# Two layers of attention and feed-forward: layer 1's attention by pairs of tiles, select products over 128 rows

## The diff under test

In layer 1's attention the tiles of a unit are taken two at a time. The order on TensorE was, for each tile: its items, its transposes, the products with V of the tile two earlier. It becomes, for each pair: its items, the products with V of the pair before, the transposes of both tiles. The items have new places, and ScalarE and VectorE follow the same order. In the feed-forward and the last stage, select and bias products that read 10 to 74 rows now read all 128, with the other rows set to zero; the down projection's table tile is copied in two parts.

```diff
     def scores_at(u):
-        if not one:
-            return ((0, 2, 4, 6), (0, 1, 3, 4))[u % 2]
         if u in (UNITS // 2, UNITS):
-            return 0, 1, 2, 3
+            return 0, 0, 1, 1
         if u == UNITS - 3:
             return 0, 0, 1, 1
-        return ((1, 3, 5, 6), (0, 1, 3, 5))[u % 2]
+        return ((1, 2, 3, 3), (0, 1, 2, 2))[u % 2]
...
+    SOON = ("S", "W", "VT")
     def steps(u, has_next):
         v = u + AHEAD
-        out = [[] for _ in range(KBS[u % 2])]
+        out = [[] for _ in range(KBS[u % 2] // 2)]
         if v < UNITS or has_next:
             for b, t in zip((3, 2, 1, 0), scores_at(u)):
                 out[t].append(("S", v, b))
+        if u == UNITS - 2 and has_next:
+            out[0].append(("VT", 0))
+        if u in (UNITS // 2, UNITS):
+            for c, t in enumerate((2, 2, 3, 3)):
+                out[t].append(("W", (4 if u == UNITS else 0) + c))
+        if u == UNITS - 3 and has_next:
+            out[1].append(("K", GH))
         j = (u + 3) // 2
...
+        if u % 2 and (j < GH or has_next):
+            out[2 if u == UNITS - 3 else 1].append(("Q", j))
+        if u == UNITS:
             out[0].append(("V", 0))
-            out[3].append(("V", 1))
+            out[1].append(("V", 1))
...
# ScalarE
+                    for pair, its in enumerate(steps(u, has_next)):
+                        if pair == 1 and u:
+                            high_out(g, place, u - 1)
+                        for kb in (2 * pair, 2 * pair + 1):
+                            n, c = first_tile[u] + kb, tile_col(u, kb)
+                            act.wait_ge(turned, g * TURN + (n + 1))
+                            act.wait_ge(pv_done, g * TURN + (n + 1))
+                            act.activation(pt_h[:, n % 4, c:HALF], tbank[n % 2][:, c:HALF], ACT.Copy).then_inc(pt_hi, 1)
...
# VectorE
+                        if pair == 1 and u:
+                            low_out(g, u - 1)
                         for it in its:
-                            if it[0] == "S":
+                            if it[0] in SOON:
                                 item(g, place, it, g * HIS + his)
+                        for kb in (2 * pair, 2 * pair + 1):
...
# TensorE
-                    for kb, its in enumerate(steps(u, has_next)):
+                    for pair, its in enumerate(steps(u, has_next)):
                         for it in its:
                             item(g, place, it)
...
-                        if kb >= LAG:
-                            times_v(g, place, u, kb - LAG)
-                        elif u:
-                            times_v(g, place, u - 1, KBS[(u - 1) % 2] + kb - LAG)
+                        for kb in (2 * pair, 2 * pair + 1):
+                            if kb >= LAG:
+                                times_v(g, place, u, kb - LAG)
+                            elif u:
+                                times_v(g, place, u - 1, KBS[(u - 1) % 2] + kb - LAG)
+                        for kb in (2 * pair, 2 * pair + 1):
...
+                            for b in range(c // P, 4):
+                                t = pe.transpose(tbank[n % 2][:, b * P:(b + 1) * P],
+                                                 block_of(u, b)[:, kb * P:(kb + 1) * P], ident[:, :])
+                            t.then_inc(turned, 1)
...
# feed-forward of layer 0, gate and up
-                            pe.matmul(zo, zero_gu[0:64 + GD, (2 * c + i) * P:(2 * c + i + 1) * P], sel_gu[0:64 + GD, :, cols], start=True, stop=True)
-                            mm = pe.matmul(so, hot[0:32 + GD, :], sel_gu[0:32 + GD, :, cols], start=True, stop=True)
+                            pe.matmul(zo, zero_gu[:, rows], sel_gu[:, :, cols], start=True, stop=True)
+                            mm = pe.matmul(so, hot_gu[:, rows], sel_gu[:, :, cols], start=True, stop=True)
...
# and down
-                        pe.matmul(zero_bank[0:F, :], hot[64:64 + GD, :], sel_dn[64:64 + GD, :], start=True, stop=True)
-                        mm = pe.matmul(scale_bank[0:F, :], hot[0:32 + GD, :], sel_dn[0:32 + GD, :], start=True, stop=True)
+                        pe.matmul(zero_bank[0:F, :], zero_tile[:, par, 0:F], sel_dn[:, :], start=True, stop=True)
+                        mm = pe.matmul(scale_bank[0:F, :], hot_tile[:, par, 0:F], sel_dn[:, :], start=True, stop=True)
...
# last stage
-        bias_parts, one_h = sb("bias_parts", [33, D], F32R), sb("one_h", [33, P], F32R)
+        bias_parts, one_h = sb("bias_parts", [P, D], F32R), sb("one_h", [P, P], F32R)
```

More of the change, by code:

```diff
@@ L924, in scores_at @@
     def scores_at(u):
-        if not one:
-            return ((0, 2, 4, 6), (0, 1, 3, 4))[u % 2]
         if u in (UNITS // 2, UNITS):
-            return 0, 1, 2, 3
+            return 0, 0, 1, 1
         if u == UNITS - 3:
             return 0, 0, 1, 1
-        return ((1, 3, 5, 6), (0, 1, 3, 5))[u % 2]
-    INVERT_AT = (0, 0) if one else (2, 1)
+        return ((1, 2, 3, 3), (0, 1, 2, 2))[u % 2]
     NORM_AHEAD = 1
-    LONG = ("K", "Q", "W", "VT")
+    SOON = ("S", "W", "VT")
     def steps(u, has_next):
         v = u + AHEAD
-        out = [[] for _ in range(KBS[u % 2])]
+        out = [[] for _ in range(KBS[u % 2] // 2)]
         if v < UNITS or has_next:
@@ L944, in steps @@
                 out[t].append(("S", v, b))
-        j = (u + 3) // 2
[L946 to L952, removed]
-            out[0].append(("V", 0))
-            out[3].append(("V", 1))
[L955 to L962, removed]
+        if u == UNITS - 2 and has_next:
[5 more added lines that the diff above has]
+            out[1].append(("K", GH))
+        j = (u + 3) // 2
+        if u % 2 and (j < GH or has_next):
+            out[2 if u == UNITS - 3 else 1].append(("Q", j))
+        if u == UNITS:
+            out[0].append(("V", 0))
+            out[1].append(("V", 1))
         return out
@@ L973, in schedule @@
     def schedule(has_next):
-        return [it for u in units_of(has_next) for tile in steps(u, has_next) for it in tile] + tail(has_next)
+        return [it for u in units_of(has_next) for pair in steps(u, has_next) for it in pair] + tail(has_next)
     start = [("K", 0), ("VT", 0), ("Q", 0), ("V", 0), ("V", 1), ("Q", 1)] if one else []
@@ L978, in attention @@
     first = list(start)
-    start += [it for u in range(2) for tile in steps(u, True) for it in tile]
+    start += [it for u in range(2) for pair in steps(u, True) for it in pair]
     N0, N = len(start), len(schedule(True))
@@ L1292, in unit @@
                 def unit(g, place, has_next, u):
-                    late = []
-                    for kb, its in enumerate(steps(u, has_next)):
-                        if any(it[0] in LONG for it in its):
-                            for it in late:
-                                item(g, place, it)
[L1298 to L1309, removed]
+                    for pair, its in enumerate(steps(u, has_next)):
[6 more added lines that the diff above has]
+                            act.activation(pt_h[:, n % 4, c:HALF], tbank[n % 2][:, c:HALF], ACT.Copy).then_inc(pt_hi, 1)
+                        for it in its:
+                            if it[0] in ("K", "Q", "V"):
+                                item(g, place, it)
+                        for it in its:
+                            if it[0] == "S":
+                                item(g, place, it)
                 def turn(g, place, has_next):
@@ L1392, in unit @@
                 def unit(g, place, has_next, u, his):
-                    for kb, its in enumerate(steps(u, has_next)):
+                    for pair, its in enumerate(steps(u, has_next)):
+                        if pair == 1 and u:
+                            low_out(g, u - 1)
                         for it in its:
-                            if it[0] == "S":
+                            if it[0] in SOON:
                                 item(g, place, it, g * HIS + his)
[L1398 to L1403, removed]
+                        for kb in (2 * pair, 2 * pair + 1):
+                            n, c = first_tile[u] + kb, tile_col(u, kb)
+                            dve.wait_ge(pt_hi, g * TURN + (n + 1))
+                            dve.tensor_tensor(pt_l[:, n % 4, c:HALF], tbank[n % 2][:, c:HALF],
+                                              pt_h[:, n % 4, c:HALF].bitcast(F32), ALU.subtract).then_inc(pt_lo, 1)
                         v = u + NORM_AHEAD
-                        if kb == INVERT_AT[u % 2] and (v < UNITS or has_next):
+                        if pair == 0 and (v < UNITS or has_next):
                             invert(g, v)
                         for it in its:
-                            if it[0] != "S":
+                            if it[0] not in SOON:
                                 item(g, place, it, g * HIS + his)
-                                his += it[0] in ("K", "Q", "V")
+                                his += 1
                     return his
@@ L1530, in unit @@
```

(54 more changed lines are left out.)

## The computation

```python
# layer 0, feed-forward: 4-bit weights with a scale and a zero for each group of 128 rows
w_gu = scales_gu[g_idx] * (nibbles(qweight_gu) - (nibbles(qzeros_gu)[g_idx] + 1))
inter = x @ w_gu
gate, up = inter[..., :1376], inter[..., 1376:]
h = silu(gate) * up
out = h @ dequant(qweight_down, qzeros_down, scales_down, g_idx_down)

# layer 1, attention: 32 query heads, 8 key/value heads, head size 128
q = (x @ w_q).reshape(B, S, 8, 4, 128);  k, v = x @ w_k, x @ w_v
scores = einsum('bqhgd,bkhd->bhgqk', q, k) * 128 ** -0.5
probs = softmax(where(causal, scores, -inf))
attn = einsum('bhgqk,bkhd->bqhgd', probs, v).reshape(B, S, 32 * 128) @ w_o
# each sublayer: x = x + layernorm(sublayer(layernorm(x)))
```

## Where the time went without the edit

| what | value |
|---|---|
| time, median of 3 | 1841.6 us (1840.37 to 1841.87) |
| profiled execution: its own time | 1840.78 us |
| its span | 1839.1 us |
| mean granted TensorE clock | 0.967 of full |
| PE busy in the span | 1684.2 us (92%) |
| DVE, ACT, POOL busy | 1057.1, 801.9, 654.2 us |
| feed-forward, 552 to 598 us: PE, DVE, ACT busy | 46.00, 23.74, 10.37 us of 46, clock 1.00 |
| attention, 1196 to 1242 us: PE, DVE, ACT busy | 43.96, 23.95, 18.48 us of 46, clock 1.00 |

### Its profile

How to read it: one execution, slowest core, us unless ns; L and a number is a source line. 1 busy time by engine, 2 the same in 40 slices (tenths; PEclk the granted TensorE clock), 3 DMA queues, 4 the chain that set the end, 5 groups by cost and what they waited for, 6 DMA issues and landing times. The chain is left out here.

```text
span 1839.1 us, 28187 instructions
## 1 busy us (share of the span) xinstructions
PE 1684.2 (92%) x8926; PEld 1318.7 (72%) x8926; DVE 1057.1 (57%) x2342; ACT 801.9 (44%) x1784; POOL 654.2 (36%) x642
## 2 busy tenths in 40 slices
PE   4979999967999957999999999999999999999876
PEld 3845555455777735788888888888888888888765
DVE  3576777476555573545555645555646555455583
ACT  3137777743222232544434534534444444344433
POOL 3023212143333322534433533532543534444352
PEclk9979999988999978999999999999999999999988
DMA  3631111022112022000000000000000010000011
GB/s 116 143 58 43 31 27 20 2 87 81 41 46 76 0 66 79 7 24 30 23 6 29 23 6 29 23 6 29 23 21 14 23 34 6 23 11 12 1 47 46
DMA packets 64143, 64.66 MB, mean 35 GB/s; under 512 B 6739, under 2 KB 43345, under 8 KB 64060
## 3 DMA queue, kind: packets, MB, share of 16 engines
q1 hardware_dynamic: 64078, 63.85, 12.9%
HBM read 51.71 MB, written 11.69 MB: 34 GB/s over the span
## 5 line engine op out<-in xcount | busy, mean ns | idle before, releaser
L1191 POOL TENSOR_TENSOR a_probs<-a_probs,a_rinv 128x128 f32<-128x128 f32 (+7 forms) x256 | 285.6, 1147 | 597.4 <-DVE a_rinv L1383 597.4
L1400 DVE TENSOR_TENSOR a_pt_l<-bank,a_pt_h 128x256 fp32r<-128x256 f32 (+1 forms) x448 | 220.0, 499 | 387.0 <-ACT a_pt_h L1302 381.0
L1302 ACT ACTIVATE a_pt_h<-bank 128x256 fp32r<-128x256 f32 (+1 forms) x448 | 199.1, 445 | 537.2 <-PE bank L1540 535.9
L1344 DVE CUSTOM_DVE_ANT_0 a_probs<-slot,mask 128x1024 f32<-128x1024 f32 (+7 forms) x256 | 192.0, 753 | 57.4 <-PE slot L392 53.9
L1540 PE MATMUL bank<-ident,a_probs 128*128 128x128 f32 x1152 | 204.4, 278 | 16.1 <-DVE a_pt_l L1400 8.9
L841 DVE CUSTOM_DVE_ANT_0 a_junk<-slot,mask 128x128 f32<-128x128 f32 (+7 forms) x256 | 181.1, 752 | 57.8 <-PE slot L863 56.3
L1265 ACT ACTIVATE a_probs<-a_probs,a_low 128x1024 f32<-128x1024 f32 (+7 forms) x256 | 197.8, 777 | 19.2 <-DVE a_low L1344 15.9
L825 ACT ACTIVATE a_pt<-bank 128x512 f32<-128x512 f32 (+3 forms) x384 | 161.3, 499 | 55.5 <-PE bank L890 53.0
L1540 PEld LDWEIGHTS bank<-ident,a_probs 128*128 128x128 f32 x1152 | 142.4, 141 | 56.3 <-DVE a_pt_l L1400 23.4
L392 PE MATMUL bank<-a_pt_h,a_vh 128*128 128x256 f32 (+1 forms) x448 | 177.9, 397 | 0.0
L392 PE MATMUL slot<-a_kh,a_qh 128*128 128x512 f32 (+3 forms) x384 | 133.8, 348 | 12.8 <-DVE a_vt L1356 5.5
(11 more groups left out here) (313 smaller groups left out, 3658.5 us busy)
## 6 DMA issues: line engine op xcount, KB each, us to landing
wq_raw<-in_L_attn_w_q SPq DMA_DIRECT2D x32, 256.0 KB, 6.3
a_wo_raw<-in_L_attn_w_o SPq DMA_DIRECT2D x32, 256.0 KB
f_raw<-in_L_ffn_qweight_gu SPq DMA_DIRECT2D x80, 64.0 KB, 2.2
a_q_stack<-q_parts SPq DMA_DIRECT2D x30, 128.0 KB
f_raw<-in_L_ffn_qweight_down SPq DMA_DIRECT2D x10, 256.0 KB, 3.1
q_first<-q_parts SPq DMA_DIRECT2D x18, 128.0 KB, 4.5
acc<-in_L_attn_resid SPq DMA_DIRECT2D x2, 1024.0 KB
q_parts<-p_rh SPq DMA_DIRECT2D x8, 256.0 KB, 3.8
```

Source lines behind the costliest of these rows:

```text
L1191: pool.tensor_tensor(block_of(u, b), block_of(u, b), rinv[:, u % NB, b:b + 1].to_broadcast([P, width(u, b)]), ALU.mult).then_inc(norm_done, 1)
L1302: act.activation(pt_h[:, n % 4, c:HALF], tbank[n % 2][:, c:HALF], ACT.Copy).then_inc(pt_hi, 1)
L1344: dve.tensor_tensor_reduce(block_of(u, b), slot_of(n)[:, 0:w], mask[:, T - w:T], 1.0, 3e38, ALU.add, ALU.min, low[:, i, b:b + 1]).then_inc ...
L1400: dve.tensor_tensor(pt_l[:, n % 4, c:HALF], tbank[n % 2][:, c:HALF], pt_h[:, n % 4, c:HALF].bitcast(F32), ALU.subtract).then_inc(pt_lo, 1)
```

## On the chip

Run time went up by 7.8%.

The changed kernel took 1985.2 us (median of 4 runs, 1984.18 to 1989.32) against 1841.7 us before: 1.0782 times as long, with a 95% interval of 1.0764 to 1.0801. The forecast was 1812 us, 1799 to 1831 us.

What follows compares the result with a forecast made beforehand. The prediction took TensorE to bound the kernel in both places changed. From 1841.6 us it took 21 for selects and 17 for pairing, added 9 for waits, and took about 2 for the last stage: 1812 us, range 1799 to 1831.

Steps and rivals of the forecast that it cites:

- TensorE sets the pace, the other engines have room.: Feed-forward and attention: TensorE busy for all 46 us of one slice and about 44 of 46 in the other.
- 2.6 us of new waits in each of eight turns.: Attention: pairs' products with V wait for their parts after the next pair's items; less 1.5 us, 9 us back.
- 1.5 us a turn were to go: Attention: present waits of 1.5 us in each of eight turns, such as one of 0.85 us, disappear.
- 224 x 0.077, about 17 us less.: Attention: the first product with V after transposes costs 77 ns extra, paid once a pair instead of once a tile.
- Together 21 us, all on the path: Feed-forward selects: 15.4 us from two groups in each of ten tiles, plus 5.5 from the down projection's wide selects.
- The reading of rows: Feed-forward: 0.77 us of a select group's 1.48 us comes from changing between 74, 42 and 128 rows, and goes.
- where 0.55 was estimated: Down projection: its two wide selects save an estimated 0.55 us, 5.5 us in all.
- about 2 us less extra fills: Last stage: its bias products save about 2 us, less extra fills and copies.
- The strongest way to slower: Attention: 0.2 us more wait per pair for its low part, 45 us against 38 gained, 1849 us; slower 0.05.

Runs made afterwards that it cites:

- the selects alone: Attention of the kernel before, with only the change's select and bias products over 128 rows, against the kernel before: 1828.37 us, ratio 0.9922.

## Looking back

### Why the prediction was wrong: the slots were released late

The main cause of the 143 us: the change put ScalarE's and VectorE's reading of Q, K and V, and VectorE's row minima, behind other work in their order, so that the two slots TensorE needs for its next items came free late. TensorE waited 134.3 us in attention, where it had waited 23.4, and got half the clock for 99.0 us instead of 6.8. With two moves on ScalarE and VectorE alone (the parts of Q, K and V ahead of the pair's tile copies and subtracts; a unit's output copy and subtract at the end of the next unit's first pair), and TensorE's order by pairs untouched, the kernel fell from 1985.2 to 1857.5 us. Each move alone gave 1912.0 and 1943.3 us.

**"TensorE sets the pace, the other engines have room."** The prediction read this off busy shares. It held for the kernel before, but this was where the reasoning broke: VectorE and ScalarE were busy for 52% and 40% of a slice of attention, and that was taken as slack. It looked only at the tiles. But a slot is handed on by a chain: Q's last product, ScalarE's copy, VectorE's low part, the next item. In the changed order the copy of Q stands behind two tile copies, and these behind transposes that come only after the pair's products with V. In the trace after, the slot is full at about 1224.9 us, ScalarE reads it at 1227.58, VectorE at 1228.64, and TensorE, 2.21 us idle, goes on at 1229.92. 50.9 us of waits were of this kind, 13.0 us for V of the same kind. Another 51.2 us were waits for row minima, for the most part of one origin: with the output's copy and subtract moved earlier they fell to 13.8 us. The order could be read from the diff before any run.

The Trainium skill states in "TensorE: Matmul & The Clock Gate", section "Architectural detail: the array is 16× 32×32, not 1× 128×128", that the queues of ScalarE and VectorE are strict FIFO. The trace agrees: ScalarE stood idle for 6.39 us ahead of the tile copies, and for the last 1.8 us of that the full slot of Q waited behind the copies.

**"2.6 us of new waits in each of eight turns."** The step named was the low parts of the tiles, needed right after the next pair's items. That term was about right: 19.2 us of such waits in the attention, 2.4 a turn, and they were 18.6 and 19.9 us in the two kernels with both moves. The waits of transposes for a low part, of which 1.5 us a turn were to go, were 8.9 us, 1.1 a turn, and went. The failed step was to take these for the only waits that change; the others came to 115.1 us, 14.4 a turn.

**The clock.** No term of the sum had it. In 3.9 us around one Q wait TensorE was busy for 1.70 us, and it then got 1.2 instead of 2.4 GHz for 3.4 us. 99.0 us at that level instead of 6.8 cost about half of the difference, 46 us. With both moves it was 20.5 us.

**"224 x 0.077, about 17 us less."** This step failed too. The first product with V behind a tile's transposes was recorded 77 ns longer than the next one, and the prediction took this as a price paid at every change from transposes to products, so that pairs would pay it half as often. Durations overlap; the starts show no such price. In the trace before, transposes start 0.11 us apart, but a product starts only 0.03 us after the last transpose, and its successor then comes about 0.08 us later than the pace. Together that is 0.11 us again: the long product holds the time of the last transpose. For one product of 384 columns the trace before gives 1218.94 (transpose), 1218.97 (product) and 1219.23 (the next), 0.29 us in all, and 0.11 for a transpose and 0.17 for a product would be 0.28. Pairing halves the number of such changes and saves next to nothing: TensorE's busy time from the first to the last score product, less half of the time at half clock, was 967.5 us before, 966.3 us after the change and 966.3 us with both moves.

So the stretch from the first to the last score product grew by 148.4 us: 103.5 us more idle time (the waits of 134.3 against 23.4 us above reach beyond this stretch), 46 us of clock, 1 us less work. With the selects alone the kernel took 1828.4 us, so the new order costs 157 us. The remaining 9 come behind this stretch: up to the last output product attention took 1204.8 us where it had taken 1047.7.

**"Together 21 us, all on the path" (the selects).** With the selects alone the kernel took 1828.4 us, ratio 0.9922, so about 14 us less. The reading of rows was right: from the first of four selects to the second product behind them pass 0.72 instead of 1.48 us. What failed is "all on the path": in one of a tile's two groups the product behind the selects now waits for VectorE's sum of the tile before, and that group takes 1.16 us. The two wide selects of the down projection gave 0.49 us (1.18 to 0.69) where 0.55 was estimated. A tile saves (180.7 - 166.0) / 9, about 1.6 us, not 2.1. The last stage, from which about 2 us less extra fills were expected, gained nothing that shows: from the last output product of attention to the end pass 67.2 us before and 66.9 us after.

The Trainium skill states in "TensorEngine Tiling (Array Packing)", section "Key Properties", that going from one tiling mode to another drains TensorE. The trace fits: selects of 256 columns behind a change between 74 and 42 rows started 0.31 us apart, with 128 rows throughout 0.12 us apart. That the difference is such a drain, no run here shows.

**The strongest way to slower** was named as 0.2 us more for the low part in each of 224 pairs, ending at 1849 us. The time went far beyond it, by waits on fewer and longer occasions, most of them for other data: 84 recorded waits in the attention, 1.6 us on average.

What stays open: with both moves the kernel is still 0.8% slower than before, though the selects give 0.8% back, so the order by pairs still costs some 29 us. In the stretch of score products 21 us of this show: 16 us more idle time, 7 us of clock, 1 us less work. Most of the idle time is waits for minima, 27.1 us against 5.4 with the selects alone. With one score block in each pair of the longer units these fell to 11.9 us and the ratio to the kernel before from 1.0083 to 1.0028, but TensorE's busy time grew by 8.8 us at equal clock, for a reason that no run shows. How much of the rest belongs to the pair order as such, and how much to places that could still be moved, was not tried.

### What to carry to other kernels

When an order is regrouped on one engine, follow each shared buffer, not only the data of the part that is regrouped: who reads it last, what stands ahead of that read in the reader's own order, and when the next writer needs it. An engine that is half idle can still be the one that holds a buffer, if its order makes it wait for something younger. Put the drain of a buffer ahead of work that waits for a later result. And price an operation by the times between starts, its neighbours' included: a longer recorded duration can be the time of the instruction before it.

### What the runs showed of the hardware

A wait of 2.2 us of TensorE, in a stretch of 3.9 us with 1.70 us of matmuls, was followed by 3.4 us at half the clock. Over the stretch of score products this made an estimated 46 us of the 148. A transpose that another transpose follows holds TensorE for 0.11 us; one that a product follows holds it for 0.03 us, and that product starts its successor about 0.08 us late (in the changed kernel 1217.99 to 1218.30 where 0.23 is the pace). This was much the same for products with V before and for score, projection and output products after.
